# Layer 1's node update of a four-layer graph network: eight partial tables summed in three plain additions in place of one strided reduction

**Profile.** One profiled execution on the slowest core, in us unless ns is written; L12 is line 12 of the kernel. 1 busy time (PEld: TensorE's weight loads), 2 busy tenths in 40 slices (PEclk: granted clock), 3 DMA queues, 4 the chain that ended last, 5 costly groups with the idle time before them and its releaser, 6 DMA issues. The chain is left out here.

```text
span 12411.2 us, 231519 instructions
## 1 busy us (share of the span) xinstructions
PE 8255.1 (67%) x43525; PEld 6069.9 (49%) x43525; DVE 7391.8 (60%) x19758; ACT 3809.7 (31%) x8650; POOL 8932.8 (72%) x7813
## 2 busy tenths in 40 slices
PE   0389999987655555555307999999999933333334
PEld 0256666655555555555305666666666622333333
DVE  3433333344555555555586999999999972222224
ACT  3122222221333333333203555555555501111111
POOL 2377777762688888888607888888888737777776
PEclk9999999995677777777658999999999955555555
DMA  5267777750577777777754666666666514555554
GB/s 226 63 178 207 212 209 208 209 139 19 123 142 140 140 143 142 140 141 143 138 144 137 167 167 167 167 166 167 167 168 167 149 47 125 130 129 129 129 129 124
DMA packets 2399712, 1842.19 MB, mean 148 GB/s; under 512 B 458290, under 2 KB 2102507, under 8 KB 2399068
## 3 DMA queue, kind: packets, MB, share of 16 engines
q1 hardware_dynamic: 1819878, 1246.40, 36.2%
q0 software_dynamic: 399616, 461.34, 20.6%
q10 hardware_dynamic: 180144, 133.66, 3.7%
HBM read 1314.36 MB, written 529.39 MB: 149 GB/s over the span
## 5 line engine op out<-in xcount | busy, mean ns | idle before, releaser
L1191 POOL DMA_INDIRECT added<-e_py,e_to x1568 | 2458.3, 1568 | 497.2 <-issue 381.3
L1501 POOL DMA_INDIRECT e_got<-by_node,e_idx x1568 | 1923.9, 1227 | 446.4 <-issue 374.4
L1812 POOL DMA_INDIRECT e_got<-by_node,e_idx x1568 | 1480.0, 944 | 633.7 <-issue 456.9
L709 POOL DMA_INDIRECT e_got<-by_node,e_idx x1568 | 1493.6, 953 | 489.1 <-issue 425.9
L1331 PE MATMUL e_pY<-e_mx,e_eq 128*128 128x130 f32 x3136 | 655.7, 373 | 1321.7 <-DVE e_mx L1268 1321.1
L1864 PE MATMUL e_pC<-ident,e_got 128*128 128x128 f32 x1568 | 435.6, 433 | 1337.9 <-DMA e_got<-by_node,e_idx 1336.3
L1331 PEld LDWEIGHTS e_pY<-e_mx,e_eq 128*128 128x128 f32 x3136 | 568.2, 271 | 1376.1 <-issue 723.0
L1864 PEld LDWEIGHTS e_pC<-ident,e_got 128*128 128x128 f32 x1568 | 280.5, 217 | 1492.8 <-issue 1294.2
L1832 DVE TENSOR_TENSOR_SCAN e_scan<-e_keep,e_scan,e_pC 128x512 f32<-128x512 bf16 x391 | 500.3, 1280 | 736.3 <-PE e_pT L1872 735.4
L1321 PE MATMUL e_pX<-e_win,e_oh 128*128 128x130 f32 x3136 | 819.9, 353 | 21.2 <-DVE e_low L1215 21.2
L1849 ACT COPY e_row<-e_pT 128x512 f32<-128x512 f32 x392 | 229.8, 586 | 1823.9 <-PE e_pT L1872 1822.5
(11 more groups left out here) (266 smaller groups left out, 23848.1 us busy)
## 6 DMA issues: line engine op xcount, KB each, us to landing
edge_rows<-e_row SPq DMA_DIRECT2D x784, 256.0 KB, 2.5
e_rel<-rank_in_window SPq DMA_DIRECT2D x588, 256.0 KB
e_win<-by_rank SPq DMA_DIRECT2D x2352, 64.0 KB
edge_rows<-e_row SPq DMA_DIRECT2D x392, 272.0 KB
e_new<-new_run SPq DMA_DIRECT2D x392, 256.0 KB
e_srow<-src_float SPq DMA_DIRECT2D x196, 512.0 KB
e_ea<-w_padded SPq DMA_DIRECT2D x196, 512.0 KB, 4.3
e_win<-by_rank SPq DMA_DIRECT2D x1176, 65.0 KB
```

The costliest lines, as they stand in the source:

```text
L709: pool.indirect_dma_start(out=got[b][:, j, :], out_offset=None, in_=plain, in_offset=bass.IndirectOffsetOnAxis(ap=idx[b][:, j:j + 1], axis ...
L1191: pool.indirect_dma_start(out=k.ADD[b % SETS * TPG + j], out_offset=bass.IndirectOffsetOnAxis(ap=to[b][:, j:j + 1], axis=0), in_=py[b][:, ...
L1501: pool.indirect_dma_start(out=got[b][:, j, :], out_offset=None, in_=plain, in_offset=bass.IndirectOffsetOnAxis(ap=idx[b][:, j:j + 1], axis ...
L1812: pool.indirect_dma_start(out=got[b][:, j, :], out_offset=None, in_=plain, in_offset=bass.IndirectOffsetOnAxis(ap=idx[b][:, j:j + 1], axis ...
```

**Timings so far.**

- time, median of 3: 12405.44 us
- lowest and highest: 12399.88 and 12409.87 us
- the profiled execution's own time: 12413.34 us
- its span in the profile: 12411.2 us
- VectorE busy: 7391.8 us (60%)
- GpSimd busy: 8932.8 us (72%)
- TensorE busy: 8255.1 us (67%)
- DMA, mean over the span: 148 GB/s

**Task.**

```python
e = jax.nn.leaky_relu(s1[src] + s2[dst], negative_slope=0.01)
...
ee = jnp.exp(e - emax[src])
denom = jax.ops.segment_sum(ee, src, num_segments=N)
attn = ee / jnp.maximum(denom[src], 1e-16)
out = jax.ops.segment_sum(attn[:, None] * mapped[dst], src, num_segments=N)
return jax.nn.relu(out)
...
x = x + _L1_gnn_ref(h, edge_index, ...)
```

**Patch.**

`total`, the sum of the eight parts, was made by one reduction over the table axis, read with a stride of 260 elements. Now the upper four parts are added to the lower four in place, then two to two, then one to one into `total`. The additions have 1040, 520 and 260 elements per partition, all contiguous. The first two are chained, so the chain counts five instructions a merge and not three.

```diff
         @block.vector
         def _(dve):
-            link = SlotChain(dve, s_ch, 3)
+            link = SlotChain(dve, s_ch, 5)
 
             def merge(i, b):
                 dve.wait_ge(ld[b], (i + 1) * (16 * ADDERS))
-                dve.tensor_reduce(total[b][:].rearrange("p j d -> p (j d)"), parts[b][:].rearrange("p t j d -> p (j d) t"), AX.X,
-                                  ALU.add).then_inc(s_sum, 1)
+                link(dve.tensor_tensor(parts[b][:, 0:4], parts[b][:, 0:4], parts[b][:, 4:8], ALU.add), i, b, 1)
+                link(dve.tensor_tensor(parts[b][:, 0:2], parts[b][:, 0:2], parts[b][:, 2:4], ALU.add), i, b, 2)
+                dve.tensor_tensor(total[b][:], parts[b][:, 0], parts[b][:, 1], ALU.add).then_inc(s_sum, 1)
                 dve.wait_ge(s_sum, nth4(i, b))
-                link(dve.tensor_scalar(den[b][:], total[b][:, :, P], 1e-16, None, ALU.max), i, b, 1)
-                link(dve.reciprocal(rden[b][:], den[b][:]), i, b, 2)
+                link(dve.tensor_scalar(den[b][:], total[b][:, :, P], 1e-16, None, ALU.max), i, b, 3)
+                link(dve.reciprocal(rden[b][:], den[b][:]), i, b, 4)
                 for j in range(NPG):
                     last = dve.tensor_scalar(new[b][:, j, :], total[b][:, j, 0:P], rden[b][:, j:j + 1], 0.0, ALU.mult, ALU.max)
-                link(last, i, b, 3)
+                link(last, i, b, 5)
```

**Forecast.** VectorE bounds layer 1's update until the loads hold it at 4.15 us a merge: 216 + 2.5 + 3.9 us, ending at 6363 instead of 6416.8, 54 us less. Other stages unchanged: 12,352 us, range 12,334 to 12,376.

**Outcome.** About level: a run takes 0.39% less time than it did.

The changed kernel took 12357.94 us (median; 12354.56 to 12363.97) against 12408.34 us for the kernel before in the same comparison: ratio 0.9961, 95% interval 0.9948 to 0.9974, so 50 us faster, more surely 32 to 65 us. The forecast was 12,352 us in a range of 12,334 to 12,376 us; it started from 12405.4 us for the kernel before, 3 us less than that kernel's median here.

The account below looks back on a forecast made before the run.

Parts of the forecast that it names:

- VectorE alone bounded the stage before: Layer 1 update: VectorE is the path, 52 merges of 5.18 us each, 3.76 us of each its strided reduction.
- The additions cost 1.04 ns per further element, 2.37 us together: Each layer 1 merge: additions of 1040, 520 and 260 elements take 1.24, 0.70 and 0.43 us; merge 5.18 to 3.85 us.
- Two more chained steps cost 0.03 us each: VectorE's new additions in each merge: two more chained steps, about 0.03 us each, estimated from the gap behind the reduction.
- The loads then hold: Layer 1 update after the change: eight loads set each merge's pace; VectorE waits a few tenths of a microsecond per merge.
- They hold it at 4.15 us a merge: SyncE's eight loads per merge: about 4.15 us, with 4.11 us from 44 issues and 4.24 us from 5.18 less 0.94.
- The forecast stage: Layer 1 update from first issue at 6140.7: 216 us of merges, 2.5 us last landing, 3.9 us last merge; end 6363 us.
- The DMA engines at 92% busy as a sign of their limit: Early in the layer 1 update: DMA engines 92% busy at 244 GB/s, named beside SyncE's 0.514 us per load.
- The strongest way to no gain: Layer 1 loads: 204 GB/s is their own rate, merge near 5.1 us, time about 12,400 us; within 0.2% given 0.05.

**Why the prediction was right, and the term that was mis-sized.**

The main cause: the node update of layer 1 runs alone on VectorE and the load queue, and the change took VectorE's summing of eight tables from one reduction of 3.75 us to three additions of 1.24 + 0.70 + 0.43 = 2.37 us in each of 52 merges. VectorE's own pace went from 5.18 to 3.86 us a merge, which would be 69 us. Some 20 us of it are not got, because the eight loads of a merge, issued one after the other from SyncE, take 4.24 us. The stage shrank from 276.1 to 226.9 us, 49 us, and the kernel from 12408.3 to 12357.9 us.

- *VectorE alone bounded the stage before.* Right. SyncE waited 38.6 us there for buffers, and with the loads on two queues under the old reduction the kernel took 12406.8 against 12406.9 us, a merge still 5.18 us.

- *The additions cost 1.04 ns per further element, 2.37 us together, and VectorE then needs 3.85 us a merge.* Right to a hundredth of a microsecond: the rows show 1242, 699 and 428 ns. With only four of the eight tables loaded, a merge took 3.86 us and the stage 71 us less than before. The straight line through 256 and 2048 elements held for in-place additions, too. The Trainium skill, in "VectorE: DVE Perf Modes", section on the perf-mode tier table, gives 2293 ns for an f32 addition of 2048 elements in SBUF; the trace has 2283 ns for one.

- *Two more chained steps cost 0.03 us each.* Near enough: the first two additions start at 6137.28 and 6138.56 us, 1.28 us apart for a duration of 1.24, so a step costs 0.04 us. Over two steps that is the hundredth between 3.85 and 3.86 us.

- *The loads then hold.* Right. With the first two additions left out the merge was 4.25 us, with them 4.24. VectorE waits 15.6 us for loads after the first merge, 0.3 us a merge as forecast, and SyncE no longer waits for VectorE.

- *They hold it at 4.15 us a merge.* This is the mis-sized term: it is 4.24 us. The forecast stage, 216 + 2.5 + 3.9 = 222 us, came out at 226.9, and 52 times 0.09 us is the whole difference. The forecast took a value between 4.11 us, from the first 44 issues, and 4.24 us, from 5.18 less SyncE's 0.94 us of waiting. The first 44 belong to the two loop steps that are written out ahead of the loop. SyncE's issues in the trace after, all of them in one row of its timeline:

```profile
6130.72 220.42 SPq L1352 DMA_DIRECT2D u_parts<-added  x416
```

The first 64 loads, ahead of the loop, took (6163.9 - 6130.7) / 64 = 0.519 us each, which is 4.15 us a merge, and the other 352 took (6351.1 - 6163.9) / 352 = 0.532 us, which is 4.26. With half the rows in each load the same step is there, from 0.48 to 0.49 us. In the loop SyncE has one more register move of 29 ns for each load (352 of them for 416 loads); that is more than the 0.013 us between the two paces, and no run shows that the moves are the reason. The 4.24 us read from the loop was the number to use: it lies within 0.02 us of the loop's pace, and that the mean over all 52 merges is 4.24 to the hundredth is chance, as eight of them ran at 4.15. The forecast of the whole time was 6 us low: this term accounts for some 5 us, and 3 us come from the kernel before, 12408.3 us here and 12405.4 us where the forecast started; the rest took 2 us back.

- *The DMA engines at 92% busy as a sign of their limit.* The forecast named this beside SyncE's issue time and did not tell the two apart. It is the issue. After the change the first merge began at 6137.3 us, 2.4 us after its eighth load was issued (6130.7 + 8 x 0.519 = 6134.9 us), and the last one at 6353.7 us, 2.6 us after the last issue ended at 6351.1. So no transfers had piled up behind the issues in 52 merges. With the loads split over two queues they moved 295 GB/s and the merge fell to VectorE's 3.86 us, the whole kernel from 12416.8 to 12349.4 us. With each load halved to 65 KB the queue still needed 0.49 us a load at 135 GB/s, and with half as many whole loads SyncE took 0.55 us for each at 139 GB/s, though it stood waiting for buffers 1.67 us of every 3.86. Before the two-queue run I held the engines for the likelier limit, for their share of 0.96, and was wrong. The Trainium skill, "DMA: Bandwidth & Descriptors", section "Issuing engines are not separate DMA queues", says that a second issuing engine saves only the sequencer's time to initiate a DMA, usually small. The runs agree that this time is what was saved. Small it was not here: at 0.53 us a load of 130 KB it set the pace of the whole stage.

- *The strongest way to no gain: that 204 GB/s was the loads' own rate.* It did not happen. After the change the same single queue moved 251 GB/s.

Why was the reduction dear in the first place? A reduction of the same size over neighbouring elements took 2.31 us for 2080 elements, 1.11 ns each, against 3.75 us, 1.80 ns each, at the stride of 260. So 1.44 us is the stride. The other operation gained nothing: three contiguous additions at 2.37 us cost about as much as one contiguous reduction at 2.31. What the change brought VectorE is the contiguous order and not the other operation. That the reduction is slow by its stride agrees with the Trainium skill, "SBUF — State Buffer", section "Specifications (TRN2)", on cachelines: these are of 16 bytes, and each access that crosses to a new one pays a penalty. Here each read lies 1040 bytes from the last. That the line is the mechanism is argued, not shown: one stride was measured.

**What to carry to other kernels.**

Before a strided reduction is replaced, read what feeds it: the gain ends where the loads take over, and that point can be read beforehand from how long the issuing queue waits for buffers (5.18 less 0.94 us gave 4.24 us, and the loop ran at 4.26). Take such a pace from the steady loop and not from the steps written out ahead of it. And a DMA share near 1 on one queue is no proof that the DMA engines are full: many loads of 130 KB from one sequencer can be bound by their issue, and then a second queue, or fewer and larger loads, is worth trying. The second queue brought the rest of the gain here, some 20 us of the stage; it gave 295 GB/s and not twice 251. Larger loads were not tried.

**What the runs showed of the hardware that was not expected.**

- The share of the DMA engines is not a measure of room left. With one queue it stood at 0.96 at 251 GB/s, with two at 1.21 at 295 GB/s, for the same transfers.
- One load of 256 rows of 520 bytes costs the issuing sequencer 0.53 us while the DMA engines move 251 GB/s and 0.55 us while they move 139. One of 128 such rows costs it 0.49 us, at 135 GB/s.
- An f32 reduction of 2080 elements takes 2.31 us over neighbours and 3.75 us over elements 1040 bytes apart; an addition of 1040 elements with two inputs, that reads as many, takes 1.24 us.
